# Attention softmax: where the maxima are subtracted and where the row sums are formed

## The edit

TensorE leaves the accumulation group of the scores open. When the negated maxima are there (now written as fp32r), it multiplies them, repeated over 120 columns each, by an identity matrix and adds them into the same bank. ScalarE then takes one exponential over 480 columns, without bias and without sums. VectorE sums the exponentials from SBUF ahead of the reciprocal, which waits for that sum. The maxima of the next pair but one wait for the shift of this pair, no longer for its exponentials.

```diff
--- before.py
+++ after.py
@@ -154,7 +154,8 @@
             prob = sb(attention, "prob", [P, 2, NT, 2, M])
             probT_h = sb(attention, "probT_h", [M, 2, 2 * N], F32R)
             probT_l = sb(attention, "probT_l", [M, 2, 2 * N], F32R)
-            neg_max = sb(attention, "neg_max", [P, 2, NT * 2])
+            neg_max = sb(attention, "neg_max", [P, 2, NT * 2], F32R)
+            ident_r = sb(attention, "ident_r", [P, P], F32R)
             prob_sum = sb(attention, "prob_sum", [P, 2, NT * 2])
             prob_rec = sb(attention, "prob_rec", [P, 2, NT * 2])
             mu_raw, mu_sq = comb, logit
@@ -191,6 +192,7 @@
 
         proj_done, projh_ready, projl_ready = sem("proj_done"), sem("projh_ready"), sem("projl_ready")
         scores_done, negmax_ready, exp_done = sem("scores_done"), sem("negmax_ready"), sem("exp_done")
+        shifted_done, identr_ready, sum_chain = sem("shifted_done"), sem("identr_ready"), sem("sum_chain")
         rec_ready, prob_ready, probT_done = sem("rec_ready"), sem("prob_ready"), sem("probT_done")
         pth_ready, ptl_ready = sem("pth_ready"), sem("ptl_ready")
         attn_done, attnh_ready, attnl_ready = sem("attn_done"), sem("attnh_ready"), sem("attnl_ready")
@@ -411,15 +413,10 @@
             def exps(b, p):
 
                 g, r = 8 * b + p, p % 2
-                act.wait_ge(negmax_ready, g + 1)
+                act.wait_ge(shifted_done, g + 1)
                 wait(act, probT_done, g - 1)
-                wait(act, rec_ready, g - 1)
-                for t in range(NT):
-                    for h in range(2):
-                        j = 2 * t + h
-                        last = nc.scalar.activation(prob[:, r, t, h, :], scores_ps[r][:, j * M:(j + 1) * M], ACT.Exp,
-                                                    bias=neg_max[:, r, j:j + 1], accum_out=prob_sum[:, r, j:j + 1])
-                last.then_inc(exp_done, 1)
+                nc.scalar.activation(prob[:, r, :, :, :].rearrange("p t h m -> p (t h m)"), scores_ps[r][:, 0:4 * M],
+                                     ACT.Exp).then_inc(exp_done, 1)
 
             def probT_high(b, p):
                 g, r = 8 * b + p, p % 2
@@ -690,7 +687,7 @@
             def maxima(b, p):
                 g, r = 8 * b + p, p % 2
                 dve.wait_ge(scores_done, g + 1)
-                wait(dve, exp_done, g - 1)
+                wait(dve, shifted_done, g - 1)
                 V.tensor_reduce(neg_max[:, r, :], scores_ps[r][:, 0:4 * M].rearrange("p (j m) -> p j m", m=M),
                                 axis=AX.X, op=ALU.max, negate=True).then_inc(negmax_ready, 1)
 
@@ -708,6 +705,9 @@
                 g, r = 8 * b + p, p % 2
                 dve.wait_ge(exp_done, g + 1)
                 wait(dve, prob_ready, g - 1)
+                V.tensor_reduce(prob_sum[:, r, :], prob[:, r, :, :, :].rearrange("p t h m -> p (t h) m"),
+                                axis=AX.X, op=ALU.add).then_inc(sum_chain, 1)
+                dve.wait_ge(sum_chain, g + 1)
                 V.reciprocal(prob_rec[:, r, :], prob_sum[:, r, :]).then_inc(rec_ready, 1)
 
             def x1_stats(b, y_ps=(misc_a, misc_b)):
@@ -802,6 +802,8 @@
                 V.memset(t[:, :, :].rearrange("p r m -> p (r m)").bitcast(F32), 0.0).then_inc(zeros_ready, 1)
             norm1_stats(0, x0_loaded)
             norm1(0)
+            dve.wait_ge(ident_ready, 1)
+            V.tensor_copy(ident_r[:, :], ident[:, :]).then_inc(identr_ready, 1)
 
             half = slice(0, INNER // 2)
             dve.wait_ge(wqh_ready, 1)
@@ -921,13 +923,14 @@
 
         @block.tensor
         def _(pe):
-            def product(o, terms, start=True, stop=True):
+            def product(o, terms, start=True, stop=True, shared=False):
 
                 n = 3 * len(terms)
                 i = 0
                 for ah, al, bh, bl in terms:
                     for lhs, rhs in ((ah, bh), (ah, bl), (al, bh)):
-                        last = nc.tensor.matmul(o, lhs, rhs, start=start and i == 0, stop=stop and i == n - 1)
+                        last = nc.tensor.matmul(o, lhs, rhs, start=start and i == 0, stop=stop and i == n - 1,
+                                                skip_group_check=shared)
                         i += 1
                 return last
 
@@ -970,8 +973,17 @@
                 for t in range(NT):
                     c = slice(t * P, (t + 1) * P)
                     last = product(scores_ps[r][:, t * K2:(t + 1) * K2],
-                                   [(q_h[:, q, c], q_l[:, q, c], k_h[:, q, :], k_l[:, q, :])])
+                                   [(q_h[:, q, c], q_l[:, q, c], k_h[:, q, :], k_l[:, q, :])], start=t == 0, stop=False,
+                                   shared=True)
                 last.then_inc(scores_done, 1)
+
+            def shift(b, p):
+
+                g, r = 8 * b + p, p % 2
+                pe.wait_ge(negmax_ready, g + 1)
+                nc.tensor.matmul(scores_ps[r][:, 0:4 * M].rearrange("p (j m) -> p j m", m=M), ident_r[:, :],
+                                 neg_max[:, r, :].unsqueeze(2).broadcast_to([P, NT * 2, M]), start=False, stop=True,
+                                 skip_group_check=True).then_inc(shifted_done, 1)
 
             def transpose_prob(b, p):
                 g, r = 8 * b + p, p % 2
@@ -1071,6 +1083,8 @@
                 project(0, p)
             for p in range(AHEAD_S):
                 score(0, p)
+            pe.wait_ge(identr_ready, 1)
+            shift(0, 0)
 
             def step_loop(b, first, last):
                 for p in range(PAIRS):
@@ -1078,6 +1092,7 @@
                         pe.wait_ge(wql_half_ready, 1)
                     if not first and p == 7:
                         transpose_comb(b - 1)
+                    near(shift, b, p, 1, first, last)
                     near(project, b, p, AHEAD, first, last)
                     if not first and p == 1:
                         output_projection(b - 1, 0, PAIRS // 2, not last)
```

## The computation

```python
def _L0_xattn_ref(q, kv, Wq, Wk, Wv, Wo, bo):      # B=8, N=256, M=120, 16 heads of 64
    qh = (q @ Wq).reshape(B, N, NUM_HEADS, HEAD_DIM).transpose(0, 2, 1, 3)
    kh = (kv @ Wk).reshape(B, M, NUM_HEADS, HEAD_DIM).transpose(0, 2, 1, 3)
    vh = (kv @ Wv).reshape(B, M, NUM_HEADS, HEAD_DIM).transpose(0, 2, 1, 3)
    scores = jnp.einsum('bhnd,bhmd->bhnm', qh, kh) * scale
    attn = jax.nn.softmax(scores, axis=-1)
    out = jnp.einsum('bhnm,bhmd->bhnd', attn, vh)
    return out.transpose(0, 2, 1, 3).reshape(B, N, INNER) @ Wo + bo

x = x + jnp.tanh(g_xattn[0]) * _L0_xattn_ref(_layernorm(x, axis=-1), ctx_512, ...)
x = x + jnp.tanh(g_ffn[0]) * _L0_ffn_ref(_layernorm(x, axis=-1), ...)   # soft mixture of 16 experts
```

## Baseline

| | us |
|---|---|
| median of 3 runs | 390.43 |
| lowest, highest | 387.63, 392.12 |
| span of the profiled execution | 388.4 |
| TensorE busy | 333.2 (86%) |
| VectorE busy | 314.2 (81%) |
| ScalarE busy | 288.9 (74%) |
| GpSimd busy | 102.8 (26%) |

### Its profile

How to read it: one execution, slowest core, us unless ns; L and a number is a source line. 1 busy time by engine, 2 the same in 40 slices (tenths; PEclk the granted TensorE clock), 3 DMA queues, 4 the chain that set the end, 5 groups by cost and what they waited for, 6 DMA issues and landing times. The chain is left out here.

```text
span 388.4 us, 8790 instructions
## 1 busy us (share of the span) xinstructions
PE 333.2 (86%) x2669; PEld 318.6 (82%) x2669; DVE 314.2 (81%) x906; ACT 288.9 (74%) x1159; POOL 102.8 (26%) x102
## 2 busy tenths in 40 slices
PE   1869889889988998899889988998899889359896
PEld 0769789789977997799779977997799779348796
DVE  5469798999899889988998899989996994740655
ACT  3779985999599959995999599959994894246121
POOL 7246252223122413241324132412231134100000
PEclk9989999999999999999999999999999899769989
DMA  7930000000000000000000000000000073000024
GB/s 234 294 100 3 2 7 2 1 3 9 1 3 0 8 0 0 0 6 0 0 0 6 0 0 0 0 0 0 0 0 3 0 161 58 3 1 0 2 81 137
DMA packets 10082, 10.90 MB, mean 28 GB/s; under 512 B 809, under 2 KB 9193, under 8 KB 10057
## 3 DMA queue, kind: packets, MB, share of 16 engines
q1 hardware_dynamic: 9578, 9.69, 8.9%
q0 software_dynamic: 208, 0.40, 0.6%
q10 hardware_dynamic: 272, 0.52, 0.4%
HBM read 8.51 MB, written 2.10 MB: 27 GB/s over the span
## 5 line engine op out<-in xcount | busy, mean ns | idle before, releaser
L309 POOL TENSOR_TENSOR prob<-prob,prob_rec 128x480 f32<-128x480 f32 x64 | 64.1, 1001 | 163.7 <-DVE prob_rec L711 163.7
L420 ACT ACTIVATE prob<-scores_ps,neg_max 128x120 f32<-128x120 f32 x256 | 89.0, 369 | 5.6 <-DVE neg_max L694 5.6
L420 ACT ACTIVATION_READ_ACCUMULATOR prob<-scores_ps,neg_max 128x1 f32 x256 | 55.2, 216 | 0.0
L930 PE MATMUL scores_ps<-k_h,q_h 128*128 128x240 f32 x128 | 40.3, 315 | 12.4 <-DVE v_l L627 10.3
L371 ACT ACTIVATE probT_h<-probT_ps 120x512 fp32r<-120x512 f32 x64 | 38.2, 597 | 10.6 <-PE probT_ps L983 10.5
L627 DVE TENSOR_TENSOR probT_l<-probT_ps,probT_h 120x512 fp32r<-120x512 f32 x64 | 43.6, 682 | 2.4 <-ACT probT_h L371 2.4
L930 PE MATMUL proj_ps<-xT_h,wq_h 128*128 128x256 f32 x128 | 39.3, 307 | 6.6 <-issue 3.5
L694 DVE TENSOR_REDUCE neg_max<-scores_ps 128x4 f32<-128x480 f32 x64 | 41.3, 646 | 4.0 <-PE scores_ps L930 3.6
L930 PE MATMUL attn_ps<-probT_h,v_h 120*128 120x256 f32 x128 | 41.0, 321 | 2.8 <-DVE attn_l L627 2.8
L371 ACT ACTIVATE attn_h<-attn_ps 128x256 fp32r<-128x256 f32 x64 | 24.6, 384 | 21.7 <-PE attn_ps L930 21.2
L983 PE MATMUL probT_ps<-ident,prob 128*120 128x128 f32 x256 | 39.5, 278 | 0.6 <-DVE probT_l L627 0.3
(11 more groups left out here) (179 smaller groups left out, 1103.6 us busy)
## 6 DMA issues: line engine op xcount, KB each, us to landing
out_dram<-out_t SPq DMA_DIRECT2D x8, 256.0 KB, 2.1
x_all<-in_x_dram SPq DMA_DIRECT2D x1, 1792.0 KB, 16.3
slot_in<-in_L_xattn_Wo_dram SPq DMA_DIRECT2D x1, 1024.0 KB, 18.5
w_t<-in_L_ffn_w_dram SPq DMA_DIRECT2D x1, 1024.0 KB
slot_in<-in_L_xattn_Wq_dram ACTq DMA_DIRECT2D x1, 512.0 KB, 4.7
wk<-in_L_xattn_Wk_dram SPq DMA_DIRECT2D x1, 512.0 KB, 5.8
wv<-in_L_xattn_Wv_dram SPq DMA_DIRECT2D x1, 512.0 KB, 7.4
slot_in<-in_L_xattn_Wq_dram SPq DMA_DIRECT2D x1, 512.0 KB, 11.3
```

The costliest lines, as they stand in the source:

```text
L309: nc.gpsimd.tensor_tensor(pr, pr, prob_rec[:, r, :].unsqueeze(2).broadcast_to([P, NT * 2, M]), ALU.mult).then_inc(prob_ready, 1)
L420: last = nc.scalar.activation(prob[:, r, t, h, :], scores_ps[r][:, j * M:(j + 1) * M], ACT.Exp, bias=neg_max[:, r, j:j + 1], accum_out=pro ...
L930: last = nc.tensor.matmul(o, lhs, rhs, start=start and i == 0, stop=stop and i == n - 1)
```

## Expected

The prediction took VectorE to bound the kernel: 390.4 us before, plus 44 us for sums and reciprocal waits in its queue, minus 3 us of fewer waits on ScalarE, gave 431 us, range 418 to 443.

## On the chip

The edit cost 9.1% of the run time.

The changed kernel takes 426.62 us (median; lowest 423.95, highest 428.23), the kernel before 391.27 us in the same comparison. The ratio is 1.091, 95% interval 1.0835 to 1.0985. The two profiled executions have spans of 426.2 and 388.4 us, so the traces differ by 37.8 us. The last step of the attention, VectorE's addition of its output to x, starts at 366.11 us instead of 330.95 us: nearly the whole difference arises in the attention.

What follows compares the result with a forecast made beforehand.

Steps and rivals of the forecast that it cites:

- VectorE bounds the kernel where the change acts.: Attention loop: VectorE, working 36.82 of 40 us, sets the pace and the other engines wait for it.
- nearly back to back: VectorE's queue in the attention loop: claimed to run with hardly any gaps, at 36.82 us of work in 40 us.
- The two largest listed waits: VectorE's waits in 160 us of the attention loop: 4.2 and 1.8 us, taken as a sign of little idle time.
- ScalarE's relief of 1.7 us a pair: Exponentials: 2.34 us per pair replaced by some 0.6 us, on an engine not setting the pace; nearly nothing off the end.
- The sum's price, 0.64 us and 0.05 us for the reciprocal behind it: VectorE's new 480-column reduction and the reciprocal's wait: 0.69 us per pair, 44 us over 64 pairs, all on the end.
- Fewer waits on ScalarE may give back about 3 us.: VectorE's queue: some of its present waits shrink as ScalarE has less to do, about 3 us off the total.
- The detour over TensorE: New path scores, maxima, TensorE, exponential, sums: covered by the pairs' lead of one step, no wait taken.
- The rival that ScalarE's chain holds the pace: ScalarE's 2.34 us between maxima and reciprocals sets the pace; about 0.15 us per pair back, 381 us; over 1% faster: 0.04.

## Afterwards

### Why the prediction was right in its total and wrong in two of its terms

The prediction was 431 us with a range of 418 to 443; the kernel takes 426.6 us, against 391.3 us before, a ratio of 1.091 (1.0835 to 1.0985). The main cause is the row sums in VectorE's queue: 64 reductions of 644 ns, 41.2 us. With these sums left out and all else of the change kept, the kernel took 395.5 us, 1.0125 times the kernel before; with the sums alone moved to VectorE, and no shift, 413.0 us, 1.053 times. The shift and the single exponential without the sums (1.25%) and the sums without these (5.3%) make 6.6%, all together 9.1%; the remaining 2.5% appear only when both are there. TensorE's clock is not the cause: at the same mean granted clock of 0.96 single executions took 390.5 us before the change and 425.2 us after it. It can be a part of single differences: at 0.964 and 0.966 the kernels with and without the sums took 424.0 and 400.5 us, 23.4 us apart, where the medians are 31 us apart.

Point by point:

- **"VectorE bounds the kernel where the change acts."** Right as to the direction, too strong as to the degree. A sum over a constant tile that nothing waits for, in the place of the real one, still gave 421.3 us, against 395.5 us without any sum. But the prediction read VectorE's 36.82 busy of 40 us in the attention as "nearly back to back". The missing 8% are some 24 us over the 300 us of the attention's steady part, and that was room. The two largest listed waits, 6.0 us in 160 us, were too small a measure of it: busy time against the stretch is the one to use.
- **ScalarE's relief of 1.7 us a pair brings nearly nothing.** The size was right (2.34 us of four exponentials and reads became 569 ns). Together with the shift, and without the sums on VectorE, it did not make the kernel faster than before: 395.5 against 393.1 us. With the shift in both kernels and no sum on VectorE, the single exponential took 395.5 us and the four with their sums 399.7 us, so the relief was worth some 4 us there, with overlapping intervals. What it buys without the shift was not run.
- **The sum's price, 0.64 us and 0.05 us for the reciprocal behind it.** Right in size: 644 ns, and 0.67 us from the start of the sum to that of the reciprocal. The 0.05 us had no row behind it; a reciprocal that waits for no sum just ahead of it started 0.56 us after a sum of the same shape, so the wait itself is about 0.11 us.
- **"Fewer waits on ScalarE may give back about 3 us."** This term was mis-sized. With the sums alone on VectorE, and ScalarE's accumulator reads gone, the kernel lost 20.0 us for 41.3 us of work. VectorE's span less busy time fell from 74.2 to 61.2 us, and one small operation became 3.2 us shorter. VectorE was busy for up to 97% of a stretch in the attention.
- **The detour over TensorE is covered by the pairs' lead of one step, so no wait is taken for it.** This step failed. The shift with its single exponential took the kernel with the sums on VectorE from 413.0 to 426.6 us at the same VectorE busy time (350.7 and 350.3 us), so all of it is idle time of VectorE. Its wait for TensorE's scores rose from 1.7 to 11.2 us and for the output projection from 2.1 to 7.2 us, as much as before the change. The shift with ScalarE's four exponentials and sums kept already cost 6.6 us, with 14.8 us of waiting for scores.
- **The rival that ScalarE's chain holds the pace, so that the kernel ends near 381 us.** No run bears it out: with ScalarE relieved, the shift kept and no sum on VectorE the kernel took 395.5 us, no less than before.

The two errors are of opposite sign and nearly the same size. For the sums and what they give back the prediction took 44 - 3 = 41 us; alone they cost 20.0 us by the medians and 23.5 us by the spans of the profiled executions, so it took 17.5 to 21 us too much. The shift, taken at nothing, cost 13.6 us by the medians and 14.3 us by the spans. So the total came out within 5 us. That closeness is luck: the range held for a reason that the prediction did not give.

What makes the shift dear is shown in part. TensorE waits 26.7 us at it for the maxima, in steps where VectorE has much to do; in the steps with the output projection VectorE then waits for TensorE. Most of the 26.7 us are not new, though: with the sums alone and no shift TensorE waited 22.2 us for VectorE ahead of the scores, and with the shift 0.6 us. From that kernel to the changed one TensorE's busy time grew by 17.2 us and its idle time fell by 2.9 us. Moving the shift behind the projection cut TensorE's wait to 11.4 us and the wait for scores to 1.9 us, but the kernel stayed at 424.8 us, as the sums now waited 5.6 us for the exponentials. A second shift product per pair, 0.20 us of TensorE's queue and so some 13 us in all, cost 4.4 us by the medians and about 6 us at the same clock; by that measure the product itself is the smaller part. That one more handshake per pair takes from TensorE the lead that used to fill VectorE's gaps fits these numbers; no run gave TensorE a longer lead (a third bank of scores), so it stays open whether that would remove it.

### What to carry to other kernels

A fused side result, like the row sum that the exponential's engine gives for 215 ns a block, is worth more than it looks when its replacement lands on a nearly full engine: price the move on the engine that receives it. Busy time against the length of a stretch tells how much new work can be swallowed: an engine at 92% is not one at 100%, and here it took in about half of 41 us, while another engine that it waited for was relieved. A new stop of a chain at one more engine is not covered for nothing because it is short: the shift cost 0.21 us a pair, of the order of the 0.20 to 0.30 us between its start and the next product's. Try it alone, and together with the rest.

### What the runs showed of the hardware

A VectorE operation on two columns took 0.93 us while GpSimd scaled the probabilities. Timeline of the kernel before (start us, duration us), then of the kernel after:

```profile
193.01 0.99 POOL L309 TENSOR_TENSOR prob<-prob,prob_rec 128x480 f32<-128x480 f32 x1
193.10 0.93 DVE L754 TENSOR_SCALAR nt<-nt 128x2 f32<-128x2 f32 x1
```

```profile
213.04 0.99 POOL L311 TENSOR_TENSOR prob<-prob,prob_rec 128x480 f32<-128x480 f32 x1
...
213.66 0.38 DVE L754 TENSOR_SCALAR nt<-nt 128x2 f32<-128x2 f32 x1
```

In both the small operation ends where the scaling by GpSimd ends (194.03 beside 194.00 us, 214.04 beside 214.03 us), whenever it began. Seven of its eight executions in either kernel overlap a GpSimd operation and end within 0.03 us of its end; the eighth, without one, took 159 and 157 ns. Its eight executions fell from 6.2 to 2.8 us in the kernel after, where it came later in GpSimd's operation, 3.4 us less of VectorE's busy time. The Trainium skill's page "SBUF — State Buffer", section "Who interferes with whom", says that VectorE in a 2-port mode and GpSimd share a port pair, that the first to issue holds it for the whole instruction and that `tensor_scalar` can enter such a mode. The trace agrees: in both timelines GpSimd's operation began first, and VectorE's ended with it. By the same section of the Trainium skill `tensor_reduce` never contends on trn2. The trace of the kernel after agrees as far as it goes: only three of its 64 sums overlapped a GpSimd operation, and they took 0.62 to 0.65 us, as all the others did (0.62 to 0.65 us).

A product whose moving operand repeats one column 120 times runs at the pace of the others. The shift has a mean of 460 ns in the records for 480 columns, and the next product starts 0.30 us after it in most cases where TensorE had waited, and 0.20 us in many where it had not; products of 256 columns start 0.12 us apart.

TensorE's granted clock stayed at 1.00 from 60 to 300 us in the kernel before, and also with the sums left out, but was 0.96 to 0.97 in stretches of 60 us of the kernel after. In a finer look, from 60 to 300 us, it is one stretch of each batch. Here TensorE's work is the first pair of numbers, the granted clock the third number from the end:

```profile
219.00:222.60 3.60, 1.84 (x15) 1.43 (x13) 3.53 (x9) 3.10 (x12) 1.14 (x1) 1.00 0.00 0
222.60:226.00 3.40, 3.37 (x16) 3.31 (x17) 3.34 (x11) 1.18 (x5) 0.00 (x0) 0.53 0.00 0
```

After 1.84 busy of 3.60 us, with a wait of 1.76 us for VectorE at the end, TensorE ran at about the lower of its two levels (0.53 of 2.4 GHz in the mean) for the next 3.40 us. The kernel with the sums alone on VectorE shows 0.97 too, so the clock does not tell that kernel from the kernel after. With the second shift product the clock was 1.00 in three of four stretches, and that kernel was slower still (431.0 us).
